# Two halves of one layer: the second half's first projections within the end of the first half, sums ahead of gathered rows, and the last store by tiles

## The chip, the cores and the metric

One core of a Trainium2 chip runs the whole kernel. The metric is device time in microseconds, from the first to the last instruction with what lies around them; lower is better. Times are medians of several executions, and one execution more is profiled.

## The reference, cut to what matters

A batch of 16 items, each 256 x 512, goes through an attention with a mask and then, as 4096 rows of 512, through a feed-forward layer with a shared part and eight experts; the input is added at the end.

```python
xt = jnp.transpose(x, (0, 2, 1))
q = xt @ Wq.T                                  # 8 heads of 32, q = k = v
scores = scale * einsum('bhqd,bhkd->bhqk', qh, qh)
logits = (scores * cmask + (1.0 - cmask) * NEG) * rmask
ctx = einsum('bhqk,bhkd->bhqd', softmax(logits), qh)
cond = transpose(ctx @ Wo.T)                   # 4096 rows of 512

rw, sel = top_k(softmax(cond @ W_router.T), 2)
sh = (silu(cond @ Wg) * (cond @ Wu)) @ Ws_down # 1408 wide, shared
shared_out = sh * sigmoid(cond @ W_sgate.T)
eo = expert e: the same with its own weights, 352 wide
out = x + shared_out + sum over the 2 chosen experts of rw * eo
```

Everything is float32; the wide products are made from a high and a low part of each operand, in three matmuls.

## The kernel before, in words

The 16 items are done in two halves of 8. Each half runs through the same stages:

1. **Attention.** For each item (256 channels by 512 positions, two tiles of 128 rows in `acc`) TensorE makes the projection (`project`, L511, once for each of two halves of the columns), ScalarE copies it to `qT` (`q_out`, L839), GpSimd multiplies it with the scaled mask `mb` (`q_of`, L377, into `qs`), ScalarE rounds it to a high part (`q_high`, L852), and GpSimd subtracts to get the low part `qs_lo` (L381). GpSimd makes from the mask `onem`, `mb`, `mcur` (`mask_of`, L362 to L366) and the four rows of `bias` (`bias_of`, L396). TensorE makes `v` by transposing `qT` (`values`, L521). Then come eight steps an item, each a query tile of 128 and four heads: `scores` on TensorE (L535), `logits` on VectorE (L1062: add the bias, keep the minimum of the row), the exponential on ScalarE (L860), transposes on TensorE (L548), copies (L1070, L867), and the product with `v` (L565). Each item's projection is made during the steps of the item before; that of the first item of a half is made ahead of its own steps. `scores` of a new item wait for both halves of its columns (`qlo_ok`).
2. **Router and dispatch**, which place each row with its two experts and scatter the rows to DRAM.
3. **First shared pair.** `pair(0)`: two blocks of 384 columns of the shared layer, in 8 units (block by group of 512 rows). A unit is `gate_up` (L599 to L601; a piece of 128 columns is 24 matmuls) and `down` of the unit before (L616 to L618; four row tiles, each in one of two banks). VectorE makes `hid` (L1110) and the low part `h_lo` (L1116), ScalarE the Silu (L896) and the high part (L902). `accumulate` (L1127) adds a row tile's bank into `acc`; `down` waits for it before it uses the bank again.
4. **Experts**, tile by tile, results back to DRAM.
5. **Second shared pair.** `pair(1)`, as stage 3 with blocks of 384 and 256 columns (20 pieces), and `combine` (L1244): for each row tile two gathered expert rows (`got`, fetched by GpSimd's indirect DMAs, L480, into a ring of four) are added to `acc`. On VectorE a unit's last piece runs in the order hid, h_lo of the piece before, `combine`, `accumulate` of the unit before. The h_lo of the last piece comes only behind the accumulate of unit 6.
6. **Store.** As each group of four row tiles gets its last sum, SyncE stores it, 1 MB in one DMA (L337). Behind the store of group 1 it loads group 0 of x for the next half; the mask of the next half's first item and the other groups of x are issued behind the store of group 3.

Every engine's program is written out by hand and runs in order; engines wait for each other by semaphores that count. SyncE begins with 49 semaphore increments (so that counts need not start at zero), then issues the constants (L252 to L256), group 0 of x, the first mask, and the rest of x. The attention's tiles lie in the same SBUF as the feed-forward's weights and gathered rows, by the order in which they are named: before the change, the tiles `qs_hi` and `qs_lo` of both buffers come first, where `got` and `raw_gu` lie later.

The second half's attention begins, on TensorE, with a wait for `x_in[0]`, two projections into one bank (the second waits for the copy of the first), and the transposes for `v`; `scores` of its first step follow when GpSimd's chain is through.

## Time and profile before

| what | value |
|---|---|
| median of 3 runs | 2040.67 us (2039.62 to 2042.71) |
| the profiled execution | 2041.69 us |
| its span, first to last instruction | 2040.1 us |
| TensorE busy | 1946.9 us, 95% |
| VectorE / ScalarE / GpSimd busy | 1116.5 / 925.2 / 366.6 us |
| mean granted TensorE clock | 0.991 |
| chain that ended last | TensorE 84%, ScalarE 6%, issue 4%, VectorE 4%, DMA 1% |

The profile is one execution. Busy time is what an engine spent in instructions; the granted clock is TensorE's, as a share of full speed (0.50 is 1.2 GHz, 1.00 is 2.4 GHz). In the rows below a line of a timeline has start, length, engine, line, operation with output and inputs, shape, number, and in brackets the idle time ahead of it and what ended it. Matmuls are pipelined, so that the length of one is more than the distance to the next.

### The profile page before, as it was taken

What the parts mean: (1) busy time and instruction counts of PE and PEld (TensorE: products, weight loads), DVE (VectorE), ACT (ScalarE), POOL (GpSimd) and SP (SyncE); (2) the same over time, 40 slices, a digit from 0 to 9 for tenths busy, and PEclk for the clock granted to TensorE, in tenths of its full rate; (3) what the DMA queues carried; (4) which work ended last, traced back from release to release, by engine and by line L of the source; (5) the groups of instructions that cost most, each with busy time, mean ns of one, the idle gap of its engine ahead of it and who ended that gap; (6) DMA issues with size and microseconds to landing.
All of it is one profiled execution on the core that took longest, in us unless ns stands there. A gap on an engine that the chain in (4) does not pass through costs nothing.

```text
span 2040.1 us, 37054 instructions
## 1 busy us (share of the span) xinstructions
PE 1946.9 (95%) x12780; PEld 1526.8 (75%) x12781; DVE 1116.5 (55%) x2302; ACT 925.2 (45%) x2035; POOL 366.6 (18%) x459
## 2 busy tenths in 40 slices
PE   6999999999989999999979999999999899999998
PEld 4666666788879998887746666667888799888876
DVE  3787777433344446434547777874333444564454
ACT  5888888321123334311158888874212233342110
POOL 3222220240000001112132222203400000011120
PEclk8999999999999999999989999999999999999999
DMA  5111201230122435422330000012310233463124
GB/s 182 43 43 43 84 2 33 88 140 29 43 69 92 135 131 178 134 57 62 116 107 7 7 12 7 2 32 102 127 41 29 74 110 130 133 203 93 42 72 134
DMA packets 87938, 161.60 MB, mean 79 GB/s; under 512 B 6650, under 2 KB 38394, under 8 KB 87795
## 3 DMA queue, kind: packets, MB, share of 16 engines
q1 hardware_dynamic: 67154, 88.01, 13.6%
q0 software_dynamic: 20640, 71.71, 10.7%
q8 instruction: 86, 1.41, 0.3%
q14 instruction: 58, 0.47, 0.1%
HBM read 102.55 MB, written 57.15 MB: 78 GB/s over the span
## 4 chain that ended last, share of the span: by engine, by line
PE 84%; ACT 6%; issue 4%; DVE 4%; DMA 1%; DVEq 0%; POOL 0%; SPq 0%; ACTq 0%; POOLq 0%
PE bank L548 9%; PE bank L599 8%; PE bank L601 8%; PE bank L600 8%; PE bank L535 5%; PE bank L761 5%; PE bank L763 4%; PE bank L762 4%; PE bank L616 4%; PE bank L565 4%; PE bank L618 4%; PE bank L617 4%; ACT probs L860 3%; PE bank L511 3%; PE bank L780 2%
## 5 line engine op out<-in xcount | busy, mean ns | idle before, releaser
L860 ACT ACTIVATE probs<-lneg,nmax 128x512 f32<-128x512 f32 x512 | 364.7, 719 | 55.6 <-PE bank L548 40.0
L1062 DVE CUSTOM_DVE_ANT_0 lneg<-bank,bias 128x512 f32<-128x512 f32 x512 | 325.3, 685 | 80.0 <-PE bank L535 73.8
L548 PEld LDWEIGHTS bank<-ident,probs 128*128 128x128 f32 x2048 | 221.5, 142 | 102.4 <-issue 52.2
L548 PE MATMUL bank<-ident,probs 128*128 128x128 f32 x2048 | 281.6, 281 | 1.5 <-DVE pT L1070 1.5
L896 ACT ACTIVATE hid<-bank 128x512 f32<-128x512 f32 x88 | 52.7, 599 | 500.2 <-PE bank L601 486.8
L599 PE MATMUL bank<-xt_hi,gu_hi 128*128 128x512 f32 x704 | 277.6, 394 | 0.0
L601 PE MATMUL bank<-xt_hi,gu_lo 128*128 128x512 f32 x704 | 275.9, 392 | 0.0
L600 PE MATMUL bank<-xt_lo,gu_hi 128*128 128x512 f32 x704 | 274.4, 390 | 0.0
L1110 DVE TENSOR_TENSOR hid<-bank,hid 128x512 f32<-128x512 f32 x88 | 60.9, 692 | 321.8 <-PE bank L601 317.5
L761 PE MATMUL bank<-gu_hi,xe_hi 128*128 128x352 f32 x584 | 195.6, 335 | 16.2 <-issue 12.9
L1070 DVE COPY pT<-bank 128x512 f32<-128x512 f32 x256 | 164.7, 685 | 60.0 <-PE bank L548 60.0
L763 PE MATMUL bank<-gu_hi,xe_lo 128*128 128x352 f32 x584 | 189.3, 324 | 0.0
L762 PE MATMUL bank<-gu_lo,xe_hi 128*128 128x352 f32 x584 | 189.2, 324 | 0.0
L1127 DVE SCALAR_TENSOR_TENSOR acc<-bank,gate,acc 128x512 f32<-128x512 f32 x128 | 95.3, 750 | 121.9 <-PE bank L618 121.9
L601 PEld LDWEIGHTS bank<-xt_hi,gu_lo 128*128 128x128 f32 x704 | 132.2, 188 | 30.9
L600 PEld LDWEIGHTS bank<-xt_lo,gu_hi 128*128 128x128 f32 x704 | 132.3, 188 | 29.2
L599 PEld LDWEIGHTS bank<-xt_hi,gu_hi 128*128 128x128 f32 x704 | 132.4, 188 | 27.5
L616 PE MATMUL bank<-dn_hi,h_hi 128*128 128x512 f32 x352 | 139.1, 395 | 13.0 <-DVE acc L1127 7.3
L867 ACT ACTIVATE pT<-bank 128x512 f32<-128x512 f32 x256 | 138.9, 593 | 26.3 <-PE bank L548 24.3
L565 PE MATMUL bank<-pT,v 128*32 128x256 f32 x2048 | 136.6, 385 | 1.0 <-DVE pT L1070 1.0
L618 PE MATMUL bank<-dn_hi,h_lo 128*128 128x512 f32 x352 | 137.5, 391 | 0.0
L617 PE MATMUL bank<-dn_lo,h_hi 128*128 128x512 f32 x352 | 137.1, 390 | 0.0
(161 smaller groups left out, 3208.4 us busy)
## 6 DMA issues: line engine op xcount, KB each, us to landing
raw_gu<-in_L_ffn_We_gate_up POOLq DMA_DIRECT2D x28, 704.0 KB, 5.9
xin<-rows SPq DMA_DIRECT2D x75, 256.0 KB, 2.7
rows<-ye SPq DMA_DIRECT2D x73, 256.0 KB, 2.0
rows<-filler SPq DMA_DIRECT2D x7, 1792.0 KB, 8.7
acc<-in_x SPq DMA_DIRECT2D x9, 1024.0 KB, 8.8
out<-acc SPq DMA_DIRECT2D x8, 1024.0 KB, 4.4
raw_dn<-in_L_ffn_We_down POOLq DMA_DIRECT2D x14, 512.0 KB, 4.5
raw_gu<-in_L_ffn_Ws_gate_up SPq DMA_DIRECT2D x8, 768.0 KB, 5.5
```

What stands on the lines that cost most here:

```text
L548: last = nc.tensor.transpose(T_BANK[r % 2][:, k * P:(k + 1) * P], probs[:, r, k * P:(k + 1) * P], ident[:, :])
L599: nc.tensor.matmul(o, gu_hi[j][:, k, cols], xt_hi[:, k, toks], start=(k == 0), stop=False)
L600: nc.tensor.matmul(o, gu_hi[j][:, k, cols], xt_lo[:, k, toks], start=False, stop=False)
L601: last = nc.tensor.matmul(o, gu_lo[j][:, k, cols], xt_hi[:, k, toks], start=False, stop=(k == KT - 1))
L616: nc.tensor.matmul(o, h_hi[:, l % 2, c, toks], dn_hi[0][:, c, :], start=(c == 0), stop=False)
L617: nc.tensor.matmul(o, h_hi[:, l % 2, c, toks], dn_lo[0][:, c, :], start=False, stop=False)
L618: last = nc.tensor.matmul(o, h_lo[:, l % 2, c, toks], dn_hi[0][:, c, :], start=False, stop=(c == len(pieces) - 1))
L761: nc.tensor.matmul(o, xe_hi[:, k, :], gu_hi[j][:, k, w], start=(k == 0), stop=False)
L762: nc.tensor.matmul(o, xe_hi[:, k, :], gu_lo[j][:, k, w], start=False, stop=False)
L763: last = nc.tensor.matmul(o, xe_lo[:, k, :], gu_hi[j][:, k, w], start=False, stop=(k == KT - 1))
L860: nc.scalar.activation(probs[:, r, :], lneg[:, r, :], ACT.Exp, bias=nmax[:, n:n + 1], scale=-1.0, accum_out=rsum[:, n:n + 1]).then_inc(e_d ...
L1062: nc.vector.tensor_tensor_reduce(out=lneg[:, r, :], in0=S_BANK[r][:, :], in1=bias[:, s % TC, :], scale=-1.0, scalar=BIG, op0=ALU.add, op1= ...
```

## The change

- **Border of the halves.** In `pair(1)` of the first half, behind unit 7's `gate_up`, TensorE makes the second half's first projection into the bank the experts used for their transposes; behind unit 6's `down` it makes the second into `C_BANK`. VectorE makes the product with the mask and the low part (`q_scaled`) in place of GpSimd: for column half 0 ahead of the last `accumulate`, for column half 1 at the start of the second half, ahead of its first `logits`. GpSimd makes mask and bias as soon as its gathers are issued. `scores` wait for the column half that they use. The first step's `scores` stand ahead of `values`.
- **SyncE at the border.** It loads the next mask once unit 3's gate/up matmuls are through (`u_done`), stores group 0, loads its first two tiles of x (`x_first`) and the other two, and then alternates stores of a group and loads of the group before. The tiles of the attention are named in another order, so that those that are written early lie where only the first block's weights of `pair(1)` lay; `bias` and `rrT` lie where `raw_gu` and `raw_dn` lay.
- **Sums.** At a unit's last piece `accumulate` stands ahead of `combine`; the last piece's h_lo stands right behind the one of the piece before, in both pairs of both halves.
- **Start.** The constants are issued ahead of the semaphore increments; ScalarE issues the first two tiles of x; the first mask is issued ahead of the rest of x; `q_scaled` replaces GpSimd's `q_of` for item 0, and the second projection uses another bank than the first.
- **End.** The last group is stored tile by tile, 256 KB each. The second half no longer loads group 0 of x once more.

```diff
+        mcur = sb(ctx, "mcur", [P, TC])
...
-            qs_hi = [sb(att, f"qs_hi{j}", [P, DC, T], F32R) for j in range(2)]
-            qs_lo = [sb(att, f"qs_lo{j}", [P, DC, T], F32R) for j in range(2)]
+            other_hi, other_lo = sb(att, "qs_hi1", [P, DC, T], F32R), sb(att, "qs_lo1", [P, DC, T], F32R)
+            bias = sb(att, "bias", [P, TC, T])
+            rrT = sb(att, "rrT", [P, T])
+            qs_hi = [sb(att, "qs_hi0", [P, DC, T], F32R), other_hi]
+            qs_lo = [sb(att, "qs_lo0", [P, DC, T], F32R), other_lo]
             qT = sb(att, "qT", [P, DC, T])
             qs = sb(att, "qs", [P, DC, T])
-            v = [sb(att, f"v{j}", [P, TC, D]) for j in range(2)]
             mb = sb(att, "mb", [P, T])
             onem = sb(att, "onem", [P, T])
-            mcur = sb(att, "mcur", [P, TC])
-            bias = sb(att, "bias", [P, TC, T])
+            v = [sb(att, f"v{j}", [P, TC, D]) for j in range(2)]
             lneg = sb(att, "lneg", [P, RG, T])
             probs = sb(att, "probs", [P, RG, T])
...
-            rrT = sb(att, "rrT", [P, T])
...
+        x_first = sem("x_first")
...
+            sp.dma_start(w_raw[:, 0], wq.rearrange("(c p) d -> p c d", p=P)).then_inc(const_in, 16)
+            sp.dma_start(w_raw[:, 1], wo.rearrange("(c p) d -> p c d", p=P)).then_inc(const_in, 16)
+            sp.dma_start(r_raw[0:E, :], w_router).then_inc(const_in, 16)
+            sp.dma_start(r_raw[E:E + 1, :], w_sgate).then_inc(const_in, 16)
+            sp.dma_start(m_raw[:, :], mask).then_inc(const_in, 16)
+
             for one in from_one:
                 sp.sem_inc(one, 1)
             for begun in (ev[0], t_done, pv_done):
                 sp.sem_inc(begun, 2)
             sp.sem_inc(ye_out, 16)
-            sp.dma_start(w_raw[:, 0], wq.rearrange("(c p) d -> p c d", p=P)).then_inc(const_in, 16)
-            sp.dma_start(w_raw[:, 1], wo.rearrange("(c p) d -> p c d", p=P)).then_inc(const_in, 16)
-            sp.dma_start(r_raw[0:E, :], w_router).then_inc(const_in, 16)
-            sp.dma_start(r_raw[E:E + 1, :], w_sgate).then_inc(const_in, 16)
-            sp.dma_start(m_raw[:, :], mask).then_inc(const_in, 16)
...
             def load_x(g, half):
-                sp.dma_start(acc[:, bass.ds(g * TPG, TPG), :], x_v[:, bass.ds(half * NT + g * TPG, TPG), :]).then_inc(x_in[g], 16)
+                skip = DC if g == 0 else 0
+                sp.dma_start(acc[:, g * TPG + skip:(g + 1) * TPG, :],
+                             x_v[:, half * NT + g * TPG + skip:half * NT + (g + 1) * TPG, :]).then_inc(x_in[g], 16)
 
             def load_mask(b):
                 sp.dma_start(mb[:, :], mask[bass.ds(b, 1), :].partition_broadcast(P)).then_inc(mask_in, 16)
 
-            load_x(0, 0)
+            load_mask(0)
+            for g in range(NG):
+                load_x(g, 0)
             for half in range(HALVES):
-                load_mask(half * BH)
-                for g in range(1, NG):
-                    sp.wait_ge(out_ok[g], 1 + 16 * half)
-                    sp.sem_inc(passed[3], 1)
-                    load_x(g, half)
...
-                for g in range(NG):
+                def store_x(g):
                     sp.wait_ge(acc_ok, 1 + YT * (SPAIRS * half + 1) + YT // 2 + TPG * (g + 1))
-                    sp.sem_inc(passed[3], 1)
-                    sp.dma_start(out_v[:, bass.ds(half * NT + g * TPG, TPG), :],
+                    sp.dma_start(out_v[:, half * NT + g * TPG:half * NT + (g + 1) * TPG, :],
                                  acc[:, g * TPG:(g + 1) * TPG, :]).then_inc(out_ok[g], 16)
-                    if g == 1:
-
-                        sp.wait_ge(out_ok[0], 1 + 16 * (half + 1))
-                        sp.sem_inc(passed[3], 1)
-                        load_x(0, HALVES - 1 - half)
-            for stored in out_ok:
-                sp.wait_ge(stored, 1 + 16 * HALVES)
-            sp.wait_ge(x_in[0], 16 * (HALVES + 1))
+
+                if half < HALVES - 1:
+
+                    sp.wait_ge(u_done, CHT * half + len(PIECES[0]) + PIECES[1].index((NG, 0)))
+                    load_mask((half + 1) * BH)
+                    store_x(0)
+                    sp.wait_ge(out_ok[0], 1 + 16 * (half + 1))
+                    sp.dma_start(acc[:, 0:DC, :], x_v[:, (half + 1) * NT:(half + 1) * NT + DC, :]).then_inc(x_first, 16)
+                    load_x(0, half + 1)
+                    for g in range(1, NG):
+                        store_x(g)
+                        if g >= 2:
+                            sp.wait_ge(out_ok[g - 1], 1 + 16 * (half + 1))
+                            load_x(g - 1, half + 1)
+                    sp.wait_ge(out_ok[NG - 1], 1 + 16 * (half + 1))
+                    load_x(NG - 1, half + 1)
+                else:
+                    for g in range(NG - 1):
+                        store_x(g)
+                    for t in range(NT - TPG, NT):
+                        sp.wait_ge(acc_ok, 1 + YT * (SPAIRS * half + 1) + YT // 2 + t + 1)
+                        sp.dma_start(out_v[:, half * NT + t:half * NT + t + 1, :], acc[:, t:t + 1, :]).then_inc(out_ok[NG - 1], 16)
+            for g, stored in enumerate(out_ok):
+                sp.wait_ge(stored, 1 + 16 * HALVES + (16 * (TPG - 1) if g == NG - 1 else 0))
...
-                    pool.wait_ge(setup_c, 1 + DC + DC)
-                    nc.gpsimd.tensor_copy(mcur[:, :], mcol[:, :, bass.ds(b, 1)].rearrange("p c b -> p (c b)")).then_inc(mcur_ok, 1)
                     nc.gpsimd.tensor_scalar(onem[:, :], mb[:, :], -1.0, 1.0, ALU.mult, ALU.add).then_inc(onem_ok, 1)
                     pool.wait_ge(onem_ok, b + 1)
                     pool.sem_inc(passed[2], 1)
                     nc.gpsimd.tensor_scalar(mb[:, :], mb[:, :], RT, None, ALU.mult).then_inc(mb_ok, 1)
+                    pool.wait_ge(setup_c, 1 + DC + DC)
+                    nc.gpsimd.tensor_copy(mcur[:, :], mcol[:, :, bass.ds(b, 1)].rearrange("p c b -> p (c b)")).then_inc(mcur_ok, 1)
...
+                if half > 0:
+                    pool.wait_ge(gu_lo_ok, 1 + NBLK * half)
+                    pool.wait_ge(dn_lo_ok, 1 + NBLK * half)
                 mask_of(half * BH)
-                q_of(half * BH, 0)
                 bias_of(half * BH, False)
...
-            def project(bi, c):
+            def project(bi, c, o=M_BANK):
 
                 for k in range(DC):
                     xk = acc[:, bass.ds(bi * DC + k, 1), :].rearrange("p a t -> p (a t)")
-                    last = nc.tensor.matmul(M_BANK[:, :], wqT[:, k, c * P:(c + 1) * P], xk, start=(k == 0), stop=(k == DC - 1))
+                    last = nc.tensor.matmul(o[:, :], wqT[:, k, c * P:(c + 1) * P], xk, start=(k == 0), stop=(k == DC - 1))
                 last.then_inc(q_done, 1)
...
-                pe.wait_ge(v_ok, 1 + 2 * b + m)
+                if o is M_BANK:
+                    pe.wait_ge(v_ok, 1 + 2 * b + m)
...
-                if s % GPB == 0:
-                    pe.wait_ge(qlo_ok, 1 + DC * (2 * m + j + 1))
+                if s % GPB in (0, TC):
+                    pe.wait_ge(qlo_ok, 1 + DC * (2 * m + j) + s % GPB // TC + 1)
...
-                        if s // GPB == 1:
+                        if next_bi == 1:
+                            pe.wait_ge(x_in[0], 16 * (half + 1))
+                            pe.wait_ge(v_ok, 1 + 2 * next_b)
+                        if next_bi == 2:
                             for g in range(1, NG):
                                 pe.wait_ge(x_in[g], 16 * (half + 1))
...
-                pe.wait_ge(x_in[0], 16 * (half + 1))
-                for c in range(DC):
-                    pe.wait_ge(qT_done, 1 + DC * half * BH + c)
-                    project(0, c)
+                if half == 0:
+                    pe.wait_ge(x_first, 16)
+                    for c in range(DC):
+                        project(0, c, (M_BANK, C_BANK)[c])
+                step_of(0, 0, False, True)
                 for n in range(2):
-                    values(half * BH, n)
-                pe.wait_ge(v_ok, 1 + 2 * (half * BH + 1))
-                for s in range(GPB):
+                    values(half * BH, n, (M_BANK, C_BANK)[n])
+                if half > 0:
+                    pe.wait_ge(acc_ok, 1 + YT * SPAIRS * half)
+                for s in range(1, GPB):
                     step_of(0, s, False, True)
...
                         gate_up(which, before, l, l // NG, l % NG)
+                        if l == UNITS - 1 and which == 1 and half < HALVES - 1:
+                            pe.wait_ge(x_first, 16 * (half + 2))
+                            pe.wait_ge(eh_lo, 1 + first_tile(pe, E))
+                            project(0, 0)
                         if l >= 1:
                             down(which, before, n, l - 1, blk)
+                    if which == 1 and half < HALVES - 1:
+                        project(0, 1, C_BANK)
                     down(which, before, n, UNITS - 1, blk)
...
+            act.dma_start(acc[:, 0:DC, :], x_v[:, 0:DC, :]).then_inc(x_first, 16)
...
-            def q_out(b, c):
+            def q_out(b, c, o=M_BANK):
                 act.wait_ge(q_done, 1 + DC * b + c + 1)
...
-                nc.scalar.activation(qT[:, c, :], M_BANK[:, :], ACT.Copy).then_inc(qT_done, 1)
-
-            def values_out(b, j, n, later=True):
+                nc.scalar.activation(qT[:, c, :], o[:, :], ACT.Copy).then_inc(qT_done, 1)
+
+            def values_out(b, j, n, later=True, o=M_BANK):
...
                 nc.scalar.activation(v[j][:, n * (TC // 2):(n + 1) * (TC // 2), :],
-                                     M_BANK[:, :].rearrange("p (t d) -> p t d", d=D), ACT.Copy).then_inc(v_ok, 1)
+                                     o[:, :].rearrange("p (t d) -> p t d", d=D), ACT.Copy).then_inc(v_ok, 1)
...
                 for c in range(DC):
-                    q_out(half * BH, c)
+                    q_out(half * BH, c, (M_BANK, C_BANK)[c])
+                    q_high(half * BH, 0, c)
                 for n in range(2):
-                    values_out(half * BH, 0, n, False)
-                    q_high(half * BH, 0, n)
+                    values_out(half * BH, 0, n, False, (M_BANK, C_BANK)[n])
                 for s in range(GPB):
                     step_of(0, s, False, True)
...
+            def q_scaled(b, c):
+
+                dve.wait_ge(qT_done, 1 + DC * b + c + 1)
+                dve.wait_ge(mb_ok, b + 1)
+                nc.vector.tensor_tensor(qs[:, c, :], qT[:, c, :], mb[:, :], ALU.mult).then_inc(qs_done, 1)
+                dve.wait_ge(qhi_ok, 1 + DC * b + c + 1)
+                nc.vector.tensor_tensor(qs_lo[0][:, c, :], qs[:, c, :], qs_hi[0][:, c, :].bitcast(F32),
+                                        ALU.subtract).then_inc(qlo_ok, 1)
...
+                if half == 0:
+                    for c in range(DC):
+                        q_scaled(0, c)
+                else:
+                    q_scaled(half * BH, 1)
                 for s in range(GPB):
                     step_of(0, s, False)
...
                         if i < len(pieces):
                             hidden(before, i)
-                        if i >= 1:
+                        if 1 <= i < len(pieces):
                             hidden_low(which, before, i - 1)
+                        if i == len(pieces) - 1:
+                            hidden_low(which, before, i)
+                        if i < len(pieces) and pieces[i][0] >= 1 and (pieces + [(UNITS, 0)])[i + 1][0] > pieces[i][0]:
+                            accumulate(n, pieces[i][0] - 1, finished)
                         for t in [t for t in range(NT) if which == 1 and COMBINE_AT[t] == i]:
                             combine(n, t)
-                        if i < len(pieces) and pieces[i][0] >= 1 and (pieces + [(UNITS, 0)])[i + 1][0] > pieces[i][0]:
-                            accumulate(n, pieces[i][0] - 1, finished)
+                    if which == 1 and half < HALVES - 1:
+                        q_scaled((half + 1) * BH, 0)
                     accumulate(n, UNITS - 1, finished)
```

## Rows read from the trace of the kernel before

**Rows 1.** Busy time by stretches of 20 us: from:to, length, engines, granted clock, DMA.
```profile
60.00:80.00 20.00, 20.00 (x191) 12.69 (x191) 15.75 (x43) 17.32 (x45) 5.95 (x7) 1.00 0.01 2
...
1020.00:1040.00 20.00, 8.94 (x37) 5.29 (x39) 2.71 (x4) 4.82 (x7) 7.43 (x8) 0.83 0.74 256
1040.00:1060.00 20.00, 17.23 (x120) 10.84 (x120) 12.93 (x37) 14.09 (x36) 7.43 (x9) 0.74 0.02 5
```
**Rows 2.** TensorE's waits, 840 to 1024.5: us in total, times, longest.
```profile
PE bank L616 <- DVE acc L1127: 3.6, 4, 1.0
PE bank L616 <- DVE h_lo L1116: 1.4, 1, 1.4
```
**Rows 3.** Timeline of TensorE at the end of the first half.
```profile
1009.76 0.40 PE L616 MATMUL bank<-dn_hi,h_hi 128*128 128x512 f32 x1
...
1012.30 0.39 PE L618 MATMUL bank<-dn_hi,h_lo 128*128 128x512 f32 x1
1013.56 0.50 PE L616 MATMUL bank<-dn_hi,h_hi 128*128 128x512 f32 x1 [0.87 <-DVE acc L1127]
1013.89 0.40 PE L617 MATMUL bank<-dn_lo,h_hi 128*128 128x512 f32 x1
...
1023.59 1.88 PE L511 MATMUL bank<-acc,wqT 128*128 128x512 f32 x4
```
**Rows 4.** Timeline of VectorE and ScalarE at unit 7's last piece, first half.
```profile
1010.03 0.69 DVE L1110 TENSOR_TENSOR hid<-bank,hid 128x512 f32<-128x512 f32 x1 [2.69 <-PE bank L601]
1010.75 0.63 ACT L902 ACTIVATE h_hi<-hid 128x512 fp32r<-128x512 f32 x1 [2.43 <-DVE hid L1110]
1011.24 1.61 DVE L1244 SCALAR_TENSOR_TENSOR acc<-got,cw,acc 128x512 f32<-128x512 f32 x2
1012.76 1.41 DVE L1127 SCALAR_TENSOR_TENSOR acc<-bank,gate,acc 128x512 f32<-128x512 f32 x2
```
**Rows 5.** Timeline, the last instruction of VectorE.
```profile
2034.39 0.75 DVE L1127 SCALAR_TENSOR_TENSOR acc<-bank,gate,acc 128x512 f32<-128x512 f32 x1 [0.61 <-PE bank L618]
```
**Rows 6.** DMA issues of the whole run: KB each, median us to landing.
```profile
rows<-ye SPq DMA_DIRECT2D x73, 256.0 KB, 2.0
...
acc<-in_x SPq DMA_DIRECT2D x9, 1024.0 KB, 8.8
out<-acc SPq DMA_DIRECT2D x8, 1024.0 KB, 4.4
...
mb<-in_cond SPq DMA_DIRECT2D x16, 256.0 KB, 3.4
```
**Rows 7.** Timeline, the start of the second half.
```profile
1031.87 0.18 POOL L362 COPY mcur<-mcol 128x4 f32<-128x4 f32 x1 [34.58 <-DMA mb<-in_cond]
...
1034.77 2.49 POOL L377 TENSOR_TENSOR qs<-qT,mb 128x512 f32<-128x512 f32 x2 [0.30 <-POOL mb L366]
...
1041.63 0.69 DVE L1062 CUSTOM_DVE_ANT_0 lneg<-bank,bias 128x512 f32<-128x512 f32 x1 [17.09 <-PE bank L535]
...
1051.57 0.50 PE L535 MATMUL bank<-qs_hi 32*128 32x512 f32 x4
...
1060.79 0.63 ACT L852 ACTIVATE qs_hi<-qs 128x512 fp32r<-128x512 f32 x1
```
**Rows 8.** The experts' begin in the first half: timeline, then a stretch of 4 us.
```profile
599.84 0.66 PE L761 MATMUL bank<-gu_hi,xe_hi 128*128 128x352 f32 x1 [2.51 <-issue]
...
600.00:604.00 4.00, 4.00 (x17) 4.00 (x18) 2.37 (x2) 0.90 (x2) 0.88 (x2) 0.62 0.02 7
```
**Rows 9.** Timeline, the start of the kernel.
```profile
3.65 0.45 SPq L252 DMA_DIRECT2D w_raw<-in_L_cond_Wq  x1
...
8.57 1.94 PE L493 MATMUL bank<-ident,w_raw 128*128 128x128 f32 x8 [8.57 <-DMA m_raw<-in_cond]
...
12.66 3.60 PE L511 MATMUL bank<-acc,wqT 128*128 128x512 f32 x4 [1.19 <-DVE wr_lo L1050]
...
26.22 0.69 DVE L1062 CUSTOM_DVE_ANT_0 lneg<-bank,bias 128x512 f32<-128x512 f32 x1 [13.65 <-PE bank L535]
```

More of the change, by code:

```diff
@@ L505, in _, with values @@
             pe.wait_ge(wr_split, 2)
-            def project(bi, c):
+            def project(bi, c, o=M_BANK):
                 for k in range(DC):
                     xk = acc[:, bass.ds(bi * DC + k, 1), :].rearrange("p a t -> p (a t)")
-                    last = nc.tensor.matmul(M_BANK[:, :], wqT[:, k, c * P:(c + 1) * P], xk, start=(k == 0), stop=(k == DC - 1))
+                    last = nc.tensor.matmul(o[:, :], wqT[:, k, c * P:(c + 1) * P], xk, start=(k == 0), stop=(k == DC - 1))
                 last.then_inc(q_done, 1)
-            def values(b, m):
+            def values(b, m, o=M_BANK):
                 pe.wait_ge(qT_done, 1 + DC * (b + 1))
-                pe.wait_ge(v_ok, 1 + 2 * b + m)
+                if o is M_BANK:
+                    pe.wait_ge(v_ok, 1 + 2 * b + m)
                 for s in range(TC // 2):
@@ L520, in values @@
                         t = m * (TC // 2) + s
-                        last = nc.tensor.transpose(M_BANK[:, s * D + c * P:s * D + (c + 1) * P],
+                        last = nc.tensor.transpose(o[:, s * D + c * P:s * D + (c + 1) * P],
                                                    qT[:, c, t * P:(t + 1) * P], ident[:, :])
```

## Prediction

> **What bounds the kernel now.** I read the busy time by stretches of 20 us first, then TensorE's waits, then the timeline at the seams. In the attention stage (60 to 80) TensorE is busy 20.00 of 20 us, at granted clock 1.00; round the border of the halves it is busy 8.94 of 20, and the 20 us behind it have 17.23 at clock 0.74 [rows 1]. So TensorE sets the time, and what can be won is where it stands still. In the feed-forward part behind the experts (840 to 1024.5) it waits twice over: 3.6 us in four places for VectorE's sum L1127, and 1.4 us for h_lo L1116 [rows 2]. The second half shows the same two sums, and the end of each first shared pair the 1.4 alone, so there are eight waits of the first kind and four of the second. The remaining losses are the start, the border, and the last store.
>
> **What a wait costs.** The matmuls of `down` start 0.23 us apart; across a wait they start 1.26 apart (1012.30 and 1013.56), and the next comes 0.33 behind [rows 3]. So a wait shown as 0.87 costs 1.26 - 0.23 + 0.10 = 1.13: 0.26 more than its idle time. The longest (1.0) costs 1.29, and the 1.4 costs 1.70.
>
> **Sums ahead of gathered rows.** At a unit's last piece VectorE runs hid at 1010.03, h_lo 0.61 behind, two gathered-row sums from 1011.24, and only at 1012.76 the first L1127 [rows 4]; TensorE restarts 0.80 later. With the gathered rows behind, L1127 would start near 1011.3, or when its bank is full: six matmuls after 1009.76, some 1.6 later with the last one's pipeline. TensorE needs that bank at 1009.76 + 12 x 0.23 = 1012.5, so the wait goes. Three of the four per half go whole (1.29 + 1.13 + 1.13 = 3.55, twice: 7.1 us). What is late next is the gather that each sum frees, but a unit's next piece ends at least 5.5 us on. Bounds 4.5 to 7.1; I take 7.1.
>
> The last h_lo now comes right behind its rounding on ScalarE (1010.75 + 0.63 [rows 4]) and no longer behind the four sums. In the first pairs that removes 1.70 each: 3.4 us. TensorE then reaches the experts earlier with nothing else on the path; were their weights late, it would be 0, so 0 to 3.4.
>
> **The end of the kernel.** Same order without a projection, from the first `down` matmul of unit 6 as zero (call it G; in the first half 1009.76). hid starts at 0.27, h_lo of the piece before at 0.88, the last h_lo at 1.6, L1127 at 2.3; TensorE restarts at 3.1 where it wanted 2.8: cost 0.4. The fourth sum starts at 6.1, the two gathered rows take 1.52, the next sum starts at 8.3, TensorE restarts at 9.1 where it wanted 8.7: cost 0.5. Before, 1.13 + 1.70 were lost here. Gain 2.83 - 0.95 = 1.9. The last sum then ends 1.9 ahead of 2034.39 + 0.75 [rows 5], and a store of one tile of 256 KB follows instead of 1024 KB: 2.0 us to landing (rows<-ye) against 4.4 (out<-acc) [rows 6]. Gain 2.4, between 1.0 (3.4 us, as a mask's 256 KB take) and 3.3 (a quarter of 4.4). Together 4.3.
>
> **The border.** Before, the first tile's L1062 starts at 1041.63, which is G + 31.9. The chain there: the mask lands at 1031.8, GpSimd (idle 34.58 us until then) makes mb and from 1034.77 qs, 1.25 each, and the rest follows [rows 7]. Now GpSimd does mask and bias while it would be idle, and two projections stand between the last matmuls. One takes 1.88 with the last record's pipeline (at 1023.59 [rows 3]), 1.72 of the queue. From G:
> - projection 0 to 1.75; `down` of unit 6 to 7.25; fourth sum 7.45; two gathered rows 8.1 to 9.65.
> - `q_scaled` stands on VectorE ahead of the last four sums: product 0.69 (as hid), wait for ScalarE's rounding 0.63, difference 0.69 (lengths as in [rows 4]), hops of 0.05: 11.7. Behind it wait the sums, and behind those TensorE.
> - second projection 7.25 to 8.97, `down` of unit 7 until bank two, wanted at 11.7, had at 12.5: 0.8 lost. Last matmul over at 15.4; scores follow at once, without a wait for the second column half.
> - the fourth sum ends 16.1. Then VectorE makes the second `q_scaled`, 2.0 us more, ahead of L1062: that starts at 18.1.
> Gain 31.9 - 18.1 = 13.8. The register read of the new `eh_lo` wait stands in TensorE's queue behind 24 queued matmuls; I cost it 0, at most the 2.51 us that stand bare where the experts' loop reads several [rows 8], so 11.3 to 13.8.
>
> Then the clock. From L1062 at 1041.63 to the third scores at 1051.57 are 9.9 us [rows 7], at clock 0.50 for most of it; at full clock the same work (scores 1.0, four L1062 2.5, transposes 2 x 1.05, projection 1.72) adds up to 7.5. After the change TensorE works until G + 17.4 and then waits for four L1062 until 20.7: 3.3 us idle. Those 2.51 us of idle left 600 to 604 at clock 0.62 [rows 8]. So part of the 2.4 is kept: 1.5, between 0 and 2.4.
> The Trainium skill ("TensorE: Matmul & The Clock Gate", Part 1) says that an idle array is throttled to half its clock and gets it back by working; by that rule alone this term would be 0 and the time 2006.1. The trace agrees in that 0.62.
>
> The next mask's load stands on SyncE behind a store and two loads of acc that wait for stores: issued near G + 22, landed by G + 29 (the megabyte of acc<-in_x takes 8.8 with others in flight [rows 6]); 2.9 for mb and 1.25 make qs ready at 33. ScalarE rounded it 9.2 behind the third scores [rows 7], so it wants it at 18.1 + 8.4 + 9.2 = 35.7. Cost 0, to 3 where it slips.
>
> **The start.** SyncE's first DMA goes from 3.65 to 0.9, for the initialisations of semaphores now stand behind the five constants [rows 9]. But ScalarE issues 512 KB of x beside them. Constants and x are 1.07 MB; at the 4.4 us of a megabyte they land at about 6.4 where TensorE began at 8.57: gain 2.0, between 2.75 (x costs nothing) and -1.65 (half of 8.8 ahead of them). The Trainium skill ("DMA: Bandwidth & Descriptors", Issuing engines are not separate DMA queues) holds that an issue from another engine brings no bandwidth; an x for nothing would make the time 0.75 less.
> Projection: from 12.66 to 10.65, 3.60 long at the slow pitch, then the second at once (1.88 to 3.6): over at 16.2 to 17.9. Copy 0.63 (as a rounding), product 0.69, rounding 0.63, difference 0.69 for each half of the columns, VectorE in place of GpSimd's 1.25: second difference ready at 19.1 to 20.5. L1062 starts there, against 26.22. With the middle of that, 19.8, and 0.4 for the scores' own slow matmuls: 6.0 us, between 2.3 and 7.5. The mask, issued near 6 and now ahead of x, gives mb at 6 + 3.4 + 2.9 = 12.3, before it is wanted at 15.
>
> **Sum.** 7.1 + 3.4 + 4.3 + 13.8 + 1.5 + 6.0 = 36.1 us. The profiled execution took 2041.69 (span 2040.1 and 1.6 round it): 2005.6. The three runs' median, 2040.67, is 1.0 lower, so the forecast is 2004.6.
>
> **Rivals.**
> B, the low clock and a late mask: the clock term 0, 3 us for the mask of the next batch, 3 less at the start. For it: the low clock behind a shorter idle stretch [rows 8], and three transfers ahead of that mask. Against: the mask has 2 us in hand, and the work ahead of the idle stretch is dense. 36.1 - 7.5 = 28.6: 2012.
> C, everything at its good end: start 7.5, clock 2.4, store 3.3: 39.4, so 2001, and to 1998 where the first attention step at the start gets the full clock too.
> D, the border stays: the first projection or its mask waits for the acc store, and the gap of 1025 to 1041 is only moved ahead of the last `down`. Then 15.3 of the sum goes: 2020. Against it: between the sums that free group 0 and G lie 120 matmuls, 27.5 us, for a store of 4.4 and a load of half a megabyte.
> E, slower than before: the attention tiles lie elsewhere in SBUF (bias, qs, v, rrT). Attention runs 128 steps of some 5.0 us (43 VectorE instructions in 20 us [rows 1]; a step has 4 L1062, 4 reads of their minima, 2 copies and 6/8 of a batch's extras, 10.75), with TensorE full. If a step grows by 0.28 us, 36 us are gone; above that the kernel is slower, at 0.4 a step 2055. Nothing in the rows speaks for an operation whose time hangs on its place; DVE has 4 us of slack in 20 [rows 1] to hide its share.
>
> **How the numbers follow.** A 0.62, its own range 2001 to 2009; B 0.20; C 0.09; D 0.05; E 0.04. From 1998 to 2014 A, B and C lie nearly whole. About 0.2% (4 us) is what a measurement can tell from no change. All but E and a rest are faster by more: 0.93; within 0.2% 0.03; slower 0.04.
>
> **What would show it.** Right: no wait of L616 for L1127 in units 3 to 5, none for h_lo anywhere; the first L1062 near 20 and some 18 us after the last gate/up matmul of the first half; GpSimd's mask and bias inside the last units; 2.5 us from last sum to the end. Wrong: a wait on TensorE for x_first or qlo, L616 waiting over 1.5 us behind `q_scaled`, a second-half q rounding that waits for GpSimd's qs, or attention steps longer than 5.2 us.

## The result, and the profile after

The kernel after takes 2014.49 us (median of 4 runs, 2012.34 to 2017.1), the kernel before 2040.14 beside it: ratio 0.9873, 95% interval 0.9856 to 0.989. So it is 25.6 us faster, where 36.1 were forecast, and half a microsecond outside the range. The profiled execution took 2015.53, its span is 2013.9 (2040.1 before), its mean granted clock 0.995 (0.991 before).

Stretches of 20 us of the kernel after (from:to, length, engines, granted clock, DMA), which answer to [rows 1]:
```profile
1000.00:1020.00 20.00, 19.47 (x83) 14.11 (x85) 11.98 (x18) 3.47 (x6) 3.37 (x5) 1.00 0.32 105
1020.00:1040.00 20.00, 16.56 (x120) 10.66 (x117) 13.92 (x38) 16.43 (x39) 4.81 (x5) 0.83 0.51 173
```
The border no longer stands still: the 20 us with 8.94 of TensorE's work are gone. The clock behind it still falls. The start of the second half in the timeline of the kernel after, VectorE first, then TensorE, which answers to [rows 3, 4, 7]:
```profile
1012.24 1.60 DVE L1290 SCALAR_TENSOR_TENSOR acc<-got,cw,acc 128x512 f32<-128x512 f32 x2
1013.75 0.69 DVE L1089 TENSOR_TENSOR qs<-qT,mb 128x512 f32<-128x512 f32 x1
...
1020.26 0.68 DVE L1089 TENSOR_TENSOR qs<-qT,mb 128x512 f32<-128x512 f32 x1
1021.64 0.69 DVE L1091 TENSOR_TENSOR qs_lo<-qs,qs_hi 128x512 fp32r<-128x512 f32 x1 [0.70 <-ACT qs_hi L884]
1022.25 0.68 DVE L1103 CUSTOM_DVE_ANT_0 lneg<-bank,bias 128x512 f32<-128x512 f32 x1
```
```profile
1004.19 1.88 PE L530 MATMUL bank<-acc,wqT 128*128 128x512 f32 x4
...
1016.54 0.50 PE L636 MATMUL bank<-dn_hi,h_hi 128*128 128x512 f32 x1 [0.53 <-DVE acc L1168]
...
1024.92 0.80 PE L555 MATMUL bank<-qs_hi 32*128 32x512 f32 x4 [3.44 <-DVE nmax L1103]
...
1032.10 0.51 PE L555 MATMUL bank<-qs_hi 32*128 32x512 f32 x4
```
The first projection stands where `down` of unit 6 began (G = 1004.19), the first logits (L1103) follow at G + 18.06 in place of G + 31.9, and one wait of 0.53 in `down` (L636) is left there. The start, answering to [rows 9], and the two sizes of store, answering to [rows 6], in the same kernel:
```profile
0.95 0.46 SPq L249 DMA_DIRECT2D w_raw<-in_L_cond_Wq  x1
...
7.00 1.94 PE L512 MATMUL bank<-ident,w_raw 128*128 128x128 f32 x8 [7.00 <-DMA m_raw<-in_cond]
...
20.27 0.69 DVE L1103 CUSTOM_DVE_ANT_0 lneg<-bank,bias 128x512 f32<-128x512 f32 x1
```
```profile
out<-acc SPq DMA_DIRECT2D x4, 256.0 KB, 2.4
```

But for the clock, all of this came near the forecast, and still some 10 us are missing. Most of them lie where nothing was expected: in the matmuls of gate and up, which the change does not touch. The groups of TensorE by line (busy us, mean ns), before and after:
```profile
L599 PE MATMUL bank<-xt_hi,gu_hi 128*128 128x512 f32 x704 | 277.6, 394 | 0.0
L601 PE MATMUL bank<-xt_hi,gu_lo 128*128 128x512 f32 x704 | 275.9, 392 | 0.0
L600 PE MATMUL bank<-xt_lo,gu_hi 128*128 128x512 f32 x704 | 274.4, 390 | 0.0
```
```profile
L619 PE MATMUL bank<-xt_hi,gu_hi 128*128 128x512 f32 x704 | 278.4, 395 | 0.0
L621 PE MATMUL bank<-xt_hi,gu_lo 128*128 128x512 f32 x704 | 278.1, 395 | 0.0
L620 PE MATMUL bank<-xt_lo,gu_hi 128*128 128x512 f32 x704 | 278.0, 395 | 0.0
```
Matmuls overlap, so the distance of their starts, called the pitch here, counts and not their length. Taken as the mean from a unit's 20th matmul on, where it has settled, it is 0.2289 us before and 0.2333 after, at clock 1.00 in both; all pitches below are taken so. The first and the last row of five starts, before (0.92 us for the four steps) and after (0.93):
```profile
400.23 0.39 PE L599 MATMUL bank<-xt_hi,gu_hi 128*128 128x512 f32 x1
...
401.15 0.39 PE L600 MATMUL bank<-xt_lo,gu_hi 128*128 128x512 f32 x1
```
```profile
400.42 0.39 PE L619 MATMUL bank<-xt_hi,gu_hi 128*128 128x512 f32 x1
...
401.35 0.39 PE L620 MATMUL bank<-xt_lo,gu_hi 128*128 128x512 f32 x1
```
2112 such matmuls by 0.0044 are 9.3 us. One stretch of the kernel before, units 0 and 1 of the last shared pair (1862 to 1896, 144 matmuls), already ran at 0.2333; without it 8.7 us were lost.

What could do that? The change allocates `mcur` for the whole run. It takes 32 bytes a partition ahead of all feed-forward tiles, and moves them all by 32. By the sizes of the tiles, each rounded up to 32 bytes, the weights `gu_hi` began 89792 bytes behind their moving operand `xt_hi` before (701 x 128 + 64), and 89824 after (701 x 128 + 96). Theory A: this place costs the time. Theory B: the changed order or traffic of the program. Theory C: TensorE falls into one of two rhythms by chance.

### The profile page after: what moved, and what is told of

Same layout as the page of the kernel before. It is cut to its first block, busy times and chain, and to the rows that moved or that the text cites. A ratio compares the mean times of both kernels' runs of the same rounds, so it can differ in the third digit from the quotient of the medians.

```text
span 2013.9 us, 37050 instructions
## 1 busy us (share of the span) xinstructions
PE 1952.0 (97%) x12780; PEld 1528.0 (76%) x12781; DVE 1122.5 (56%) x2310; ACT 925.1 (46%) x2035; POOL 358.6 (18%) x451
## 4 chain that ended last, share of the span: by engine, by line
PE 87%; ACT 6%; issue 4%; DVE 3%; DMA 1%; DVEq 0%; SPq 0%; ACTq 0%
PE bank L568 9%; PE bank L619 8%; PE bank L621 8%; PE bank L620 8%; PE bank L555 5%; PE bank L792 5%; PE bank L794 5%; PE bank L793 5%; PE bank L636 4%; PE bank L638 4%; PE bank L637 4%; PE bank L585 4%; ACT probs L892 3%; PE bank L530 3%; PE bank L811 3%
## 5 line engine op out<-in xcount | busy, mean ns | idle before, releaser
L1103 DVE CUSTOM_DVE_ANT_0 lneg<-bank,bias 128x512 f32<-128x512 f32 x512 | 325.3, 685 | 48.9 <-PE bank L555 41.9
L1168 DVE SCALAR_TENSOR_TENSOR acc<-bank,gate,acc 128x512 f32<-128x512 f32 x128 | 95.8, 750 | 125.1 <-PE bank L638 124.9
L636 PE MATMUL bank<-dn_hi,h_hi 128*128 128x512 f32 x352 | 138.7, 394 | 1.0 <-DVE acc L1168 1.0
```

What stands on the lines that cost most here:

```text
L636: nc.tensor.matmul(o, h_hi[:, l % 2, c, toks], dn_hi[0][:, c, :], start=(c == 0), stop=False)
L1103: nc.vector.tensor_tensor_reduce(out=lneg[:, r, :], in0=S_BANK[r][:, :], in1=bias[:, s % TC, :], scale=-1.0, scalar=BIG, op0=ALU.add, op1= ...
```

## The experiments

**The allocation alone, on the kernel before (e1).**
```diff
+        mcur = sb(ctx, "mcur", [P, TC])
...
-            mcur = sb(att, "mcur", [P, TC])
```


> The kernel before with one edit: the small tile mcur (16 bytes a partition, 32 reserved) is allocated for the whole run, as in the kernel after, so that every tile of the feed-forward stage begins 32 bytes later; no instruction is added, removed or reordered. Theory A (the place of the feed-forward tiles in SBUF makes the 2112 gate and up matmuls start every 0.2333 us in place of 0.2289): the kernel becomes slower by 2112 x 0.0045 = 9.4 us, to 2049.6, and the pitch reads 0.2333 in all four shared-expert stages. Theory B (the order of the instructions, the start, or the traffic of the changed kernel does it): the time stays at 2040.1 and the pitch at 0.2289, with 0.2333 only in the stretch from 1862 to 1895 where the kernel before has it too. Theory C (TensorE falls into one of two rhythms by chance when a stage begins): the pitch differs from run to run, and times spread over 2035 to 2050.


2049.92 us against 2040.95 (ratio 1.0037, 1.0023 to 1.0051), and a pitch of 0.2333 in every unit of all four pairs. No instruction differs from the kernel before. That is theory A, and B and C fall: one moved tile makes the kernel 9 us slower by the medians (7.6 by the ratio).

**64 bytes in place of 32, on the kernel after (e2).**
```diff
-        mcur = sb(ctx, "mcur", [P, TC])
+        mcur = sb(ctx, "mcur", [P, 4 * TC])
```


> The kernel after with mcur allocated four times as wide (64 bytes a partition), so that the feed-forward tiles begin 64 bytes later than in the kernel before, and not 32; nothing else. Theory A with a period of 64 bytes: pitch 0.2289 again, 2014.5 - 9.9 = 2004.6 us. Theory A with only the old place being good, and theory B: pitch 0.2333, 2014.5. Theory C: anything between.


1997.55 us, ratio 0.9782 (0.9765 to 0.9798): 16.9 us below the kernel after, and 7 below what theory A with a period of 64 gave. The pitch is not the old 0.2289 but 0.2267, which no gate or up matmul of either kernel had. In its timeline the four steps take 0.90:
```profile
395.19 0.39 PE L619 MATMUL bank<-xt_hi,gu_hi 128*128 128x512 f32 x1
...
396.09 0.39 PE L620 MATMUL bank<-xt_lo,gu_hi 128*128 128x512 f32 x1
```
The weights now lie a whole multiple of 128 bytes behind x. So the kernel before had not been at the best place either.

**Both operands moved (e3), and one buffer of two (e4).** In e3 `mcur` is the first tile of all, ahead of `acc`, on the kernel after; e4 is the kernel before with
```diff
+            sb(ffn, "pad_a", [P, 8])
             gu_hi0, gu_lo0 = sb(ffn, "gu_hi0", [P, KT, 2 * IW], F32R), sb(ffn, "gu_lo0", [P, KT, 2 * IW], F32R)
+            sb(ffn, "pad_b", [P, 8])
```


> The kernel after with mcur as the first tile of all, so that the moving operand of the gate and up matmuls (the transposed x) begins 32 bytes later too, as their weights do. Theory A1 (where the weights lie by themselves): pitch 0.2333, 2014.5 us. Theory A2 (how weights and moving operand lie to each other): pitch 0.2289, 2004.6. Theory B: 2014.5.

> The kernel before with 32 bytes left free ahead of the first of the two weight buffers of gate and up, and 32 more behind it: only that buffer's tiles lie 32 bytes off, everything behind them 64. The first four units of each stage read the first buffer, the last four the second. Theory A: pitch 0.2333 in units 0 to 3 and 0.2289 in units 4 to 7 of each stage; about half of 9.4 us, 2044.8 us. Theory B: no change, 2040.1. Theory C: no pattern by buffer.


e3: 2003.47 us (ratio 0.9815, 0.9799 to 0.9832), pitch 0.2289, though its weights lie where those of the kernel after lie. Only the distance to x is the old one again. It even has the old odd stretch: 0.2333 in units 0 and 1 of the last pair. e4: 2042.76 us (ratio 1.0011, 1.0001 to 1.002), with 0.2333 in units 0 to 3 of every pair and 0.2267 in units 4 to 7. The expected time, 2044.8, missed because the second buffer, 64 bytes further, had come to the best distance. With 1152 matmuls dearer by 0.0044 (144 of them already were) and 960 cheaper by 0.0022 it comes to +2.3 us; +1.8 were measured. Within one run the pitch follows the buffer: it is the weights' place that counts, not that of `down`'s operands or of the hidden tiles.

**Two more distances (e11, e12), on the kernel after.** e11 gives `mcur` 96 bytes; e12 is e3 with 64 more bytes behind the small tiles, so that weights and x both begin 32 bytes behind a multiple of 128.


> The kernel after with 96 bytes for mcur, so that the weights of gate and up lie 32 bytes behind a multiple of 128, and the moving operand on one. Theory A2 with 32 like 96: pitch 0.2333, near 2014.5 us. Theory A2 with a cost that grows with the distance: a pitch between 0.2267 and 0.2289, near 2000.

> The kernel after with mcur as the first tile of all (as e3) and 64 unused bytes a partition ahead of the attention and feed-forward tiles: the transposed x and the weights of gate and up both begin 32 bytes behind a multiple of 128. Theory A2 (only the distance of the two within 128 bytes counts): pitch 0.2267 as in e2, near 1997.6 us. Theory A1' (both must begin at a multiple of 128, or of 64): pitch 0.2289 or 0.2333, 2003 to 2014 us.


Groups of TensorE by line in e11, then in e12; the weights begin at the same byte in both, and only x differs:
```profile
L619 PE MATMUL bank<-xt_hi,gu_hi 128*128 128x512 f32 x704 | 278.6, 396 | 0.0
L620 PE MATMUL bank<-xt_lo,gu_hi 128*128 128x512 f32 x704 | 278.5, 396 | 0.0
L621 PE MATMUL bank<-xt_hi,gu_lo 128*128 128x512 f32 x704 | 278.4, 395 | 0.0
```
```profile
L620 PE MATMUL bank<-xt_hi,gu_hi 128*128 128x512 f32 x704 | 274.3, 390 | 0.0
L622 PE MATMUL bank<-xt_hi,gu_lo 128*128 128x512 f32 x704 | 274.1, 389 | 0.0
L621 PE MATMUL bank<-xt_lo,gu_hi 128*128 128x512 f32 x704 | 274.1, 389 | 0.0
```
e11: 2010.24 us in its one run, pitch 0.2333. e12: 1997.70 us (ratio 0.9787, 0.9758 to 0.9815), pitch 0.2267 as in e2. So the distance between stationary and moving operand decides, counted within 128 bytes:

| distance from x to the weights, within 128 bytes | pitch, us | kernels |
|---|---|---|
| 0 | 0.2267 | e2 and its variants (e5 to e8, e10), e12, e9, second buffer of e4 |
| 64 | 0.2289, and 0.2333 in one stretch | before, e3 |
| 32, 96 | 0.2333 | e11; after, e1, first buffer of e4 |

**The change at equal placement (e9).** The kernel before, with 64 unused bytes behind its small tiles:
```diff
         first = sb(ctx, "first", [P, E + 1])
+        sb(ctx, "pad", [P, 16])
```


> The kernel before with 64 unused bytes a partition ahead of its attention and feed-forward tiles: the weights of gate and up then begin at a multiple of 128 bytes, as the transposed x does (in the kernel before 64 bytes off such a multiple). Nothing else. Theory A2 (what counts is how far the weights lie from the moving operand, in steps within 128 bytes: 0 gives a pitch of 0.2267, 64 gives 0.2289, 32 or 96 gives 0.2333): 2112 x 0.0022 = 4.6, the stretch at 0.2333 in the second half 0.6, and the down matmuls behind gate and up, which begin at the old pitch, 1.3 us: 2040.9 - 6.5 = 2034.4 us. Rival (the fast pitch of e2 comes from the changed program, not from the place): 2040.9, pitch 0.2289.


2032.04 us, ratio 0.9958 (0.9944 to 0.9972), pitch 0.2267. The expected 2034.4 is inside the interval. By the ratios, since it ran on another chip than e2, the change (e2 has the same distance) is worth 0.9958 - 0.9782 = 0.0176 of 2041, 35.9 us, with some 4 us either way by the two intervals; the medians alone give 34.5. The forecast's sum was 36.1, so it holds to that accuracy and no better.

**Single steps undone (e5, e6), on e2.** e5 puts the loop over `combine` ahead of `accumulate` again; e6 stores the last group by `store_x` like the others.


> Base: the kernel after with 64 bytes for mcur (e2, 1997.6 us). One edit undone: the sums of the gathered rows stand ahead of a unit's accumulation again, as in the kernel before. By the prediction's term TensorE waits again for the accumulation in the last four units of each half: 7.1 us in all (4.5 to 7.1), 2004.7 us, and the waits of the first down matmul of a tile on acc rise from 1.0 to some 8 us. Rival: VectorE has time to spare once the low halves come early, and the sums' place is worth nothing: 1997.6.

> Base: e2, 1997.6 us. One edit undone: the last group of four tiles is stored by one transfer after its last sum. By the prediction's term 2.4 us come back, 2000.0, and the time from the last down matmul to the end of the span goes from 3.7 to 6.1 us. Rival: four transfers of one tile cost as much as one of four, 1997.6.


These two and the runs below ran on another chip than e2 as well, so ratios to the kernel before are compared. e5: 2005.76 us, ratio 0.9821 (0.9805 to 0.9838) where e2 had 0.9782, 8.0 us more. TensorE's waits in e2, and in e5 (us, times, longest):
```profile
PE bank L636 <- DVE acc L1168: 1.0, 3, 0.5
```
```profile
PE bank L636 <- DVE acc L1168: 7.5, 7, 1.7
```
The waits are back: 6.5 us more, and 4 more of them at the prediction's 0.26 beyond their idle time make 7.5, where the forecast took 7.1. e6: 1998.76 us, ratio 0.9784 (0.9768 to 0.9801), which cannot be told from e2. Its trace shows the term: from the last sum (L1168, here L1165) to the end of the span 1997.3 - 1991.73 = 5.6 us, in e2 1997.6 - 1994.33 = 3.3. In e6 and in e2:
```profile
1991.73 0.75 DVE L1165 SCALAR_TENSOR_TENSOR acc<-bank,gate,acc 128x512 f32<-128x512 f32 x1 [0.61 <-PE bank L635]
```
```profile
1994.33 0.75 DVE L1168 SCALAR_TENSOR_TENSOR acc<-bank,gate,acc 128x512 f32<-128x512 f32 x1 [0.61 <-PE bank L638]
```
That is 2.3, where 2.4 were forecast; by the time alone it is not shown. In these two executions e6 is also 1.25 us quicker from first logits to third scores at the border, for the reason told next, which hides half of it.

**The border's chain and the clock (e7, e8, e10), on e2.** e7 cuts `q_scaled` in two, and makes the second column half's product behind the second of the last four sums and its difference behind the third. e8 adds, ahead of the second scores of the second half,
```diff
                     pe.wait_ge(acc_ok, 1 + YT * SPAIRS * half)
+                    for n in range(3):
+                        nc.tensor.matmul(T_BANK[0][:, :], ident[:, :], wqT[:, :, :].rearrange("p k d -> p (k d)"),
+                                         start=True, stop=True)
```
e10 has both, with two such matmuls.


> Base: e2, 1997.6 us. One edit: at the border, VectorE makes the second scaled projection (product, then low half) between the last accumulations, in the time in which it waits for TensorE, and not between the last accumulation and the first logits; there it takes 0.68 + 0.70 + 0.61 = 2.0 us today. Theory A (the border's chain runs over VectorE): first logits 1.9 us earlier, 1995.7; and if the shorter idle time of TensorE ahead of the second scores (3.44 us today, 1.5 then) keeps its clock at 1.00, up to 2.4 us more, 1993.3. Rival: the first logits wait for the scores or for the mask then, and nothing comes of it, 1997.6.

> Base: e2, 1997.6 us. One edit: three matmuls whose result nobody reads fill most of the 3.44 us in which TensorE waits for the first logits of the second half; after that wait the granted clock is 0.50 to 0.66 for some 8 us today. Theory A (the idle time lets the clock fall, and the slow matmuls behind it, 0.80 and 0.66 us in place of 0.51 and 0.40 for scores, set the pace): the clock stays at 1.00, and the third scores come 1.5 us earlier (0.8 to 2.4), 1996.1. Theory B (the first two steps run at VectorE's and ScalarE's pace): the clock stays up and the time at 1997.6. Theory C: the filling matmuls delay the second scores, 1998.5.

> The kernel after with three edits: 64 bytes for mcur (as e2), the second scaled projection between the last accumulations (as e7), and two matmuls whose result nobody reads in the idle time ahead of the second scores of the second half (as e8, which had three). From first to third scores e2 took 12.9 us, e7 9.96, e8 9.85. Theory A (chain over VectorE and low clock are two separate costs, 1.9 and 3.0 us): some 8.1 us from first to third scores, 1997.6 - 4.9 = 1992.7 us. Theory B (they are one: the short idle time of e7 had given back most of the clock already): 9.4 us, 1994.1. Rival (the fillers run into the second scores and delay them): 10 us or more, 1994.6.


Stretches of 6 us from the first scores on (engines, granted clock, DMA), in e2, e7, e8, and in e6, whose program is that of e2 here:
```profile
1010.00:1016.00 6.00, 2.56 (x27) 1.59 (x25) 4.48 (x11) 4.02 (x7) 0.00 (x0) 0.94 0.73 227
1016.00:1022.00 6.00, 6.00 (x24) 3.74 (x25) 2.53 (x8) 4.40 (x12) 0.00 (x0) 0.50 1.01 372
```
```profile
1010.00:1016.00 6.00, 4.14 (x37) 2.48 (x36) 4.03 (x11) 3.72 (x7) 0.00 (x0) 0.90 0.74 235
1016.00:1022.00 6.00, 6.00 (x36) 4.25 (x37) 4.03 (x11) 5.61 (x16) 0.00 (x0) 0.81 1.00 366
```
```profile
1009.00:1015.00 6.00, 5.24 (x32) 2.70 (x34) 4.48 (x11) 4.14 (x7) 0.00 (x0) 1.00 0.72 222
1015.00:1021.00 6.00, 6.00 (x52) 4.04 (x45) 4.45 (x13) 6.00 (x18) 0.00 (x0) 1.00 1.01 382
```
```profile
1009.00:1015.00 6.00, 2.56 (x29) 1.91 (x32) 4.48 (x11) 4.44 (x9) 0.00 (x0) 1.00 0.72 207
1015.00:1021.00 6.00, 6.00 (x32) 3.70 (x29) 3.18 (x10) 4.44 (x11) 0.00 (x0) 0.72 0.99 375
```
TensorE idles 3.44 us ahead of the second scores in e2, 1.86 in e7 and 0.77 in e8, and of these only in e8 does the clock stay up. ScalarE, behind TensorE in this stage, works 4.40 of the second 6 us in e2 and 6.00 in e8.

| from the starts in the timelines, us | e2 | e7 | e8 | e10 |
|---|---|---|---|---|
| first scores to first logits | 2.77 | 1.18 | 2.76 | 1.18 |
| first logits to third scores | 10.13 | 8.78 | 7.09 | 7.56 |
| first to third scores | 12.90 | 9.96 | 9.85 | 8.74 |
| whole kernel, ratio to before | 0.9782 | 0.9765 | 0.9772 | 0.9763 |

The same wait does not cost the same in each execution. Seven kernels have the same program from the first scores on, and the same 3.44 us of idle time. From first logits to third scores, after takes 9.86, e2 10.13, e5 9.69 and e11 9.63, but e3 takes 8.76, e6 8.88 and e12 8.86. In e6 the second scores still run at full clock (0.51 and 0.44 long, 0.80 and 0.66 in e2), and the clock falls behind them. Over the 10 us from the second scores on the granted clock is 0.69 to 0.74 in the first four, 0.83 in the other three, 0.83 in e7 too, and 1.00 in e8 and e10. What decides between the two is open. e2's profiled execution is also its slowest of four (1999.24; the fastest took 1995.13).

So the table's sizes against e2 have to be read with care. VectorE's chain is worth 1.6 (first scores to first logits), whichever kernel it is compared with. That e7's shorter idle time keeps some of the clock is not shown: its 8.78 is what e3, e6 and e12 reach with 3.44. In e8 the clock stays up, which is theory A. That is worth 3.0 against e2, and 1.7 to 1.8 against e3, e6 and e12, where 1.5 (0.8 to 2.4) was expected.

e10 gives 4.2 against e2, where 1.6 and 3.0 make 4.6 (and 4.9 were expected): its first logits to third scores take 7.56, e8's 7.09. In its trace ScalarE's first exponential starts 2.81 us behind the first logits (1.64 in e8), at the end of a table load of 1.28; whether that alone makes the difference was not tested.

The ratios of e7 and e8 lie inside each other's intervals and that of e2's (some 0.0016 each way), so the whole kernel's time alone would not have told these apart. e10 has the lowest median: 1992.87 us (1991.98 to 1995.16), ratio 0.9763 (0.9749 to 0.9777), 48.6 us below the kernel before beside it, but it is not told apart from e7 and e8 either. That 1992.7 were expected is closer than this interval of 2.9 us each way can vouch for.

## Why the prediction missed

Gains by stretch, from the starts of the same instructions in both timelines:

| stretch | forecast | measured |
|---|---|---|
| start, to the end of the first attention | 6.0 | 6.3 |
| end of each first pair (h_lo) | 1.7 + 1.7 | 1.9 + 1.8 |
| sums in the second pair of the first half | 3.55 | 3.9 |
| border, to the first logits | 13.8 | 13.8 |
| clock behind the border | 1.5 | 0.1 |
| second pair and end of the second half | 3.55 + 1.9 + 2.4 | 5.7 + 2.4 |
| gate and up matmuls | 0 | -8.7 |
| both expert stages | 0 | -1.0 |

The measured h_lo and sums are the stage's change with the loss of its own gate and up matmuls (count by 0.0044) put back. The sum is 26.2, and the spans differ by as much. Without the last two rows it is 35.9 where 36.1 were forecast; that it comes so near is in part luck, as the clock gave 1.4 less and the others together 1.2 more.

**The step that failed** is the cost of the allocation, which the sum left at 0. The prediction saw that tiles move in SBUF, but asked it only of the attention stage (rival E), where the slowdown would be in VectorE's steps, and wrote that nothing in the rows speaks for an operation whose time hangs on its place. Attention did not slow: from the third scores of the second half to its first gate matmul both kernels take 355.2 us. The shared experts' matmuls did, by 8.7 us; e1 shows the place alone does it, e3 that the change at the old distance lands at 2003.5, 1.1 us below the forecast, and e2 that at the best distance it lands at 1997.6. So rival E had the right kind of cause at the wrong tiles, and priced it only from 36 us upward. A hint stood in the trace of before: matmuls of one shape, 128x512, started 0.2289 apart in most gate and up units, 0.2333 in one stretch, and 0.2267 in `down` once it ran. Three rhythms of one operation at one clock ask for a reason. Rival B came to 2012 by a low clock, a late mask and 3 us less at the start; only the clock was there, so that its time, the nearest of all, came out by luck.

**The clock term** was the second miss, 1.5 against 0.1 in the profiled execution. The full-clock end of its range held: the work from first logits to third scores was put at 7.5 us (its four items add up to 7.3), and e8 took 7.09. What failed in this execution was a middle value between the two ends: 3.44 us of idle time gave the low clock as fully as the long wait before had, and the second scores still take 0.80 and 0.66. The Trainium skill ("TensorE: Matmul & The Clock Gate", Part 1) says that an idle array is throttled to half its clock until work frees it. The trace agrees, with 0.50 from 1016 to 1022 in e2 and 1.00 in e8. The prediction had cited that rule with its time, 0 for this term, and had not followed it. But the term is no single number: with the same program and the same wait, e3, e6 and e12 took 8.76 to 8.88 where the kernel before took 9.94, so 1.1 to 1.2 of it were there.

**The others held.** The border by its own steps: first logits at G + 18.06 where 18.1 were worked out, a wait shown as 0.53, which is a cost of 0.79 by the prediction's own rule, where 0.8 was worked out, the second scaling last in the chain. No wait for `x_first`, and no late mask. The sums ahead of gathered rows by e5, the store by the trace of e6, the start by 26.22 - 20.27 = 5.95 (TensorE began at 7.00, 1.6 earlier and not 2.0). The expert stages, which nothing changed, differ by up to 2 us between before and after; in the first half, from the last `down` to the first gate matmul, they took 261.0 to 264.4 over before, after and e1 to e4, with no order that follows an edit, and stay unexplained.

## What to carry to other kernels

An allocation is an edit like any other: when a tile is added, moved or made longer, work out where each matmul's two operands come to lie against each other, and compare the starts of untouched matmuls before explaining the rest. A group's busy time hides this (278 against 276 us); the distance of starts over a whole unit shows it. Where TensorE must wait a few microseconds, look at what the stretch behind costs at the low clock, and whether work without use is cheaper than the wait.

## What the runs showed of the hardware

The starts of back-to-back 128x512 matmuls with 4-byte operands lay, once settled, 0.2267, 0.2289 or 0.2333 us apart at clock 1.00, by the distance of stationary from moving operand within 128 bytes: 0, 64, or 32 and 96. At 2.4 GHz these are 544, 549.3 and 560 cycles. At distance 64 the steps are not even: in before they go 0.232, 0.226 and 0.229 over and over, by line. Only distances in steps of 32 bytes were tried. The Trainium skill ("SBUF — State Buffer", Operand start alignment) lets an operand begin at any multiple of its element size, and says that this is a rule of what is legal, not of speed: every place here was legal, and some 15 us of 2014 hung on it (the four shared stages of after against those of e2). In `down` stationary `h_hi` and moving `dn_hi` lie at distance 0 in every kernel by the sizes of the tiles, and it settles at 0.2267 in all of them. Why distance 64 runs at 0.2333 in one stretch of before and of e3, at the same place of the program, is open; so is what in the reading of the operands makes the 16 cycles.

At the border an idle time of 3.44 us was followed by a granted clock of 0.69 to 0.74 over the next 10 us in four kernels and of 0.83 in three; 1.86 us by 0.83, and 0.77 us by 1.00, each in one.
